# Depthwise products in three mixed-size steps on disjoint array tiles, eight accumulating banks, edge lines over DRAM

## Chip, cores, metric

The kernel runs on all 8 cores of one Trainium2 chip, an image of the batch on each; nothing is exchanged between cores. The time is the device time of the slowest core in microseconds.

## What is computed

Input x is 8 x 32 channels x 384 x 384 in float32. Four layers run one after the other, each of the form x = x + conv(groupnorm(x)), with 16 groups of two channels:

```
x = x + dynamic_depthwise(gn(x), L0 weights)   # 3x3, one kernel per image and channel
x = x + conv(sign(gn(x)), sign(W))             # 3x3, dense, 32 -> 32 channels
x = x + dynamic_depthwise(gn(x), L2 weights)
x = x + dynamic_depthwise(gn(x), L3 weights)
# dynamic_depthwise: pooled mean -> relu(p @ w1 + b1) @ w2 + b2 -> 32 kernels of 3x3
```

## The kernel before, in words

An image lies in SBUF as `y`: each of the 128 partitions holds one position of an 8 x 16 phase grid (8 rows of phases in pairs, so that 32 partitions are two rows of 16 columns, a "block"), and along the partition 32 channels of 48 x 24 = 1152 elements. A 3x3 depthwise convolution then is a product with a banded 128 x 128 matrix per channel: an output block of 32 partitions takes from its own block and the two beside it (cyclically, with a move by one image row across the seam), and from 20 lines of neighbours that lie outside the patch, the "halo", plus lines of constants that take off the mean and mend the border.

The three depthwise layers are numbered d = 0, 1, 2, and the dense layer stands between d = 0 and d = 1. In a depthwise layer TensorE makes 96 "banks" of 384 columns: 32 channels in 8 rounds of 4, three thirds each, so 12 banks a round. `center_products` (L1057 on) makes the 12 products of a bank, one block row `q` after the other, three output blocks each, every one a 32 x 32 tile of the array (`tile_product`, L1053-1055); `halo_products` adds four more tiles of one array row. So all matrix work of the depthwise layers bears line L1054. The loop in `depthwise` runs 5 steps for 4 banks: in each step the four array rows work on different banks, and row q of a bank waits (`rows_done`) until the row before it has ended on that bank. float32 products are two passes each in the trace. Six PSUM banks accumulate; banks 6 and 7 hold statistics, taps and tables.

ScalarE and VectorE take turns to move pairs of banks back into `y` (L646, L896, L899); in d = 1 ScalarE moves all, and VectorE makes statistics (L906). In d = 0 ScalarE also makes the signs of the finished channels (L657), which GpSimd (and SyncE for the last two pairs) writes to DRAM for the dense layer (`write_signs`, L461). VectorE makes the weights of the next round (`center_weights` L786/L794, `halo_weights` L803/L810) from taps that `first_weights` scales (L861 to L867).

The halo buffer has 8 slots, one for each round; block row `ROWS[u]` of a slot carries the lines of channel u of the round. It is filled by `copy_halos` (L410), from x in d = 0 and by copies from `y` within SBUF in d = 1 and 2, in two sets a layer (`SETS`), half of the copies issued by SyncE and half by GpSimd, constants by SyncE (L494). GpSimd then clears the strips at the image's side (`mend`, L576) and releases TensorE. SyncE's queue in order: loads of x with the first halo set amid them, the second set, reads of the signs, halos of d = 1, halos of d = 2, stores of the result.

A layer starts with statistics, `layer_taps` (L1030 to L1050: products of 128 x 128 and 32 x 128 tiles with filler products `turn_over`, L1025), and `first_weights`.

Of the kernel before, what the change touches and what calls it, by code (L numbers as in the profile page):

```python
# [27 lines left out]
HID = 128  # L28
# [26 lines left out]
BANKS = 6  # L55
ROWS = (1, 2, 3, 0)
W_CHUNKS = 2

# [5 lines left out]
LEFT, RIGHT, CORNERS, CONSTS, MORE_CONSTS = 0, 1, 2, 18, 3  # L64
# [21 lines left out]
A_W = ROUNDS * N * 4  # L86
CENTER_BYTES = ROUND_CH * 3 * SUBS * 4
W_BYTES = CENTER_BYTES + P * 4
# [21 lines left out]
M_HALO_TX = M_HALO + 3 * R  # L110
# [3 lines left out]
NEAR_HALO = NEAR_CENTER  # L114
MASKS = M_NEAR + NEAR_HALO + P
# [4 lines left out]
def halo_lines():  # L120

    lines = {}
    for r in range(R):
        lines[4 * r + LEFT] = (r, -1)
        lines[4 * r + RIGHT] = (r, S)
    for n, at in enumerate(((-1, -1), (-1, S), (R, -1), (R, S))):
        lines[4 * n + CORNERS] = at
    return lines


def const_lines():

    patch = np.indices((G, WS))
    top, bottom, left, right = patch[0] == 0, patch[0] == G - 1, patch[1] == 0, patch[1] == WS - 1
    out = np.indices((R, S))
    above, below, first, last = out[0] == 0, out[0] == R - 1, out[1] == 0, out[1] == S - 1
    tap = np.indices((3, 3))
    all_taps = np.ones((3, 3))  # L140
    kinds = [(np.ones((G, WS)), np.ones((R, S)), -all_taps),
             (top, above, tap[0] == 0), (bottom, below, tap[0] == 2), (left, first, tap[1] == 0),
             (right, last, tap[1] == 2),
             (top & left, above & first, -1.0 * ((tap[0] == 0) & (tap[1] == 0))),
             (top & right, above & last, -1.0 * ((tap[0] == 0) & (tap[1] == 2))),
             (bottom & left, below & first, -1.0 * ((tap[0] == 2) & (tap[1] == 0))),
             (bottom & right, below & last, -1.0 * ((tap[0] == 2) & (tap[1] == 2)))]
    return {4 * n + CONSTS if n < 4 else 4 * (n - 4) + MORE_CONSTS: kind for n, kind in enumerate(kinds)}


def shape_constants():
# [11 lines left out]
    for p in range(P):  # L163
        a, x = p % 2, p % SUBS // 2
        ty = np.zeros((3, 3, 2), np.float32)
        near = np.zeros((2, 3, S), np.float32)
        for to in range(3):
            for b in range(2):
                dy = a - b - 2 * (to - 1)
                if abs(dy) <= 1:  # L170
                    ty[dy + 1, to, b] = 1.0
                    near[b, to] = np.abs(np.arange(S) - x) <= 1
# [62 lines left out]
def block_of(c):  # L235

    return ROWS[c % ROUND_CH]

# [986 lines left out]
```

## Time and profile before

| | us |
|---|---|
| runs | 712.68, 702.14, 702.68; median 702.68 |
| profiled execution | 700.36, span of its slowest core 698.3 |
| other cores' spans | 689.9 to 697.3 |
| TensorE busy | 524.0 (75%) |
| VectorE, ScalarE, GpSimd busy | 321.1, 229.3, 154.8 |

The stages of the slowest core, read off the chain of waits: the first product of d = 0 at 92.7 us, its last about 237; the dense layer's products from about 272 to 362; d = 1 from 399 to 541; d = 2 from 555 to 691. Engine names: PE is TensorE's matmuls, PEld its weight loads, DVE VectorE, ACT ScalarE, POOL GpSimd, SPq the queue of SyncE.

### The profile page before, as it was taken

Reading aid. Unit: us, or ns where it says so; the run is one execution under the profiler, and the core shown is the slowest. Engines: PE = TensorE matmul, PEld = TensorE weight load, DVE = VectorE, ACT = ScalarE, POOL = GpSimd, SP = SyncE. Lnnn points to the kernel's source line nnn. Section 1 sums busy time; section 2 is a strip of 40 time slices with the busy share of each in tenths; the row PEclk is TensorE's granted clock in tenths of the full one; section 3 lists DMA queues with packets and bytes.
Section 4 is the critical chain, followed back from the end, with each engine's and each line's share of the span. In section 5 each row is a group of like instructions: output and inputs, shape, how many; then the busy total and the mean of one; then the engine's idle time right before and its main releaser. Section 6 shows DMA issues by size and latency. Waiting matters only on the chain.

```text
span 698.3 us, 24187 instructions; the slowest of 8 cores (689.9 to 698.3 us)
## 1 busy us (share of the span) xinstructions
PE 524.0 (75%) x10984; PEld 235.2 (34%) x10984; DVE 321.1 (46%) x881; ACT 229.3 (33%) x447; POOL 154.8 (22%) x171
## 2 busy tenths in 40 slices
PE   0000699999999724676465879999999999999995
PEld 0000444444344312443233523333333533333331
DVE  4532672222222100878899755555554653322221
ACT  3454501444424611366566012322232011111110
POOL 9500101000000001466668802004100410000000
PEclk9999989999979866889796879999999699999998
DMA  8997720111611439999911631004100414443434
GB/s 249 276 305 257 226 86 12 40 39 40 67 41 43 57 44 130 120 127 122 118 40 27 95 117 45 3 3 58 33 3 3 67 48 161 158 158 148 159 146 146
DMA packets 49213, 70.11 MB, mean 100 GB/s; under 512 B 33939, under 2 KB 37398, under 8 KB 48726
## 3 DMA queue, kind: packets, MB, share of 16 engines
q1 hardware_dynamic: 40640, 52.71, 31.3%
q0 software_dynamic: 7456, 15.04, 9.7%
q8 instruction: 86, 1.41, 0.9%
q10 hardware_dynamic: 1014, 0.82, 0.4%
q14 instruction: 17, 0.14, 0.1%
HBM read 32.53 MB, written 23.99 MB: 81 GB/s over the span
## 4 chain that ended last, share of the span: by engine, by line
PE 64%; DMA 13%; SPq 13%; DVE 4%; issue 3%; ACT 2%; POOL 1%; ACTq 0%; DVEq 0%
PE acc L1054 58%; SPq L480 7%; DMA arena<-signs 6%; SPq L410 4%; PE acc L1169 3%; DMA signs<-arena 3%; SPq L494 2%; DMA arena<-arena 2%; PE acc L1025 2%; DMA y<-x 1%; DVE shared L945 1%; DMA arena<-y 1%; DVE arena L961 1%; DVE y L975 1%; POOL arena L456 1%
## 5 line engine op out<-in xcount | busy, mean ns | idle before, releaser
L1054 PE MATMUL acc<-y,arena 32*32 32x384 f32 (+1 forms) x6912 | 397.5, 500 | 0.9 <-DVE arena L794 0.8
L1054 PE MATMUL acc<-arena 32*32 32x384 f32 x2304 | 250.6, 503 | 19.3 <-PE acc L1054 8.5
L646 ACT ACTIVATE y<-acc 128x768 f32<-128x768 f32 x96 | 77.8, 810 | 326.4 <-PE acc L1054 326.4
L1054 PEld LDWEIGHTS acc<-y,arena 32*32 32x32 f32 x6912 | 138.0, 104 | 97.3 <-ACT y L646 30.2
L1025 PE MATMUL acc<-b_sb,cst 128*128 128x288 f32 x126 | 47.1, 535 | 89.3 <-DMA y<-x 73.9
L1169 PE MATMUL acc<-arena,wd 128*32 128x384 fp8e4 (+2 forms) x1344 | 61.8, 349 | 51.7 <-DMA arena<-arena 46.6
L1054 PEld LDWEIGHTS acc<-arena 32*32 32x32 f32 x2304 | 45.1, 103 | 163.4 <-PE acc L1054 135.7
L906 DVE BATCH_NORM_STATS2 shared<-y 128x6 f32<-128x384 f32 x96 | 48.9, 551 | 65.1 <-ACT y L646 65.1
L896 DVE TENSOR_SCALAR_CACHE_REDUCE y<-acc 128x768 f32<-128x768 f32 x24 | 23.0, 957 | 96.2 <-PE acc L1054 96.2
L1025 PEld LDWEIGHTS acc<-b_sb,cst 128*128 128x128 f32 x126 | 31.2, 257 | 102.1 <-issue 79.7
L899 DVE COPY y<-acc 128x768 f32<-128x768 f32 x24 | 23.0, 957 | 87.8 <-PE acc L1054 87.8
L1169 PEld LDWEIGHTS acc<-arena,wd 128*32 128x32 fp8e4 x1344 | 37.4, 107 | 76.3 <-DMA arena<-arena 48.2
L600 POOL TENSOR_TENSOR y<-arena,y 128x1536 f32<-128x1536 f16 x18 | 57.2, 3210 | 10.5 <-DVE arena L961 10.4
L710 ACT ACTIVATE arena<-acc 128x768 f16<-128x768 f32 x48 | 36.2, 814 | 70.5 <-PE acc L1169 37.8
L961 DVE STREAM_TRANSPOSE arena<-arena 128x1536 f32<-128x1536 f32 x12 | 34.4, 2865 | 44.6 <-ACT arena L710 44.6
L410 POOL DMA_DIRECT2D arena<-y x64 | 35.0, 556 | 88.7 <-ACT y L646 88.1
L945 DVE BATCH_NORM_STATS2 shared<-y 128x6 f32<-128x192 f32 x156 | 41.6, 344 | 10.3 <-POOL y L600 9.7
L657 ACT ACTIVATE arena<-y,neg_mean 128x1152 fp8e4<-128x1152 f32 (+2 forms) x36 | 39.2, 1142 | 0.6 <-DMA signs<-arena 0.2
L827 DVE BATCH_NORM_STATS2 shared<-y 128x6 f32<-128x384 f32 x45 | 22.0, 545 | 34.2 <-DMA y<-x 34.1
L461 POOL DMA_DIRECT2D signs<-arena x14 | 7.7, 548 | 124.2 <-ACT arena L657 124.2
L576 POOL TENSOR_SCALAR arena<-arena,cst 128x96 f32<-128x96 f32 (+2 forms) x12 | 15.7, 1391 | 72.5 <-DMA arena<-y 52.0
L634 ACT ACTIVATE arena<-y 128x1152 f32<-128x1152 f32 x15 | 17.4, 1162 | 28.4 <-DMA y<-x 28.4
(83 smaller groups left out, 303.5 us busy)
## 6 DMA issues: line engine op xcount, KB each, us to landing
y<-x SPq DMA_DIRECT2D x60, 288.0 KB, 13.5
out<-y SPq DMA_DIRECT2D x56, 288.0 KB, 3.2
arena<-signs SPq DMA_DIRECT2D x10, 500.0 KB, 11.7
arena<-arena POOLq DMA_DIRECT2D x12, 375.0 KB, 4.8
signs<-arena POOLq DMA_DIRECT2D x14, 312.5 KB, 2.6
out<-y SPq DMA_DIRECT2D x24, 96.0 KB, 2.0
arena<-consts SPq DMA_DIRECT2D x8, 216.0 KB
arena<-arena POOLq DMA_DIRECT2D x12, 124.2 KB, 5.3
```

The lines of the kernel that those rows point to most:

```text
L410: eng.dma_start(halo[line:line + (count - 1) * line_step + 1:line_step, first:end, to:to + size], of[source:source + (count - 1) * step + ...
L480: sp.dma_start(y_in(0)[s:P:BLOCKS, chans, cols], x.rearrange("p c g w -> p c (g w)")[SUBS * s:SUBS * (s + 1), chans, cols])\
L600: nc.gpsimd.tensor_tensor(to, add, to, ALU.add).then_inc(pool_added, 1)
L646: nc.scalar.activation(to, of, ACT.Identity, accum_out=sums[:, g, k:k + 1] if d == 0 else None)\
L657: last = nc.scalar.activation(to, of, ACT.Sign, bias=neg_mean[:, g:g + 1], saturate=False)
L710: nc.scalar.activation(to.rearrange("p (b x) n -> p b x n", b=2), acc[:, 2 * t:2 * t + 2, 0:KN].rearrange("p b (x n) -> p b x n", n=HN), A ...
L906: last = nc.vector.bn_stats(pair_stats[:, c // 2 % 2, odd, k, :], y_out(1)[:, c + odd, k * KN:(k + 1) * KN])
L945: last = nc.vector.bn_stats(dense_stats[:, c, w, :], y[:, c, w * WN:(w + 1) * WN])
L961: nc.vector.transpose(d_in_pairs[n % D_SLOTS], d_stage_pairs).then_inc(d_turned, 1)
L1025: nc.tensor.matmul(acc[:, 0, 0:C * TAPS], ones, b2_sb[:], start=True, stop=True)
L1054: return nc.tensor.matmul(acc[SUBS * col:SUBS * (col + 1), n % BANKS, cols], weights, moving, tile_position=(SUBS * row, SUBS * col), **flags)
L1169: last = nc.tensor.matmul(acc[SUBS * i:SUBS * (i + 1), t, done * HN:(done + count) * HN], wd[:, dx + 1, a], source, start=dx == 0, stop=dx ...
```

## The change

Each bank is made in three steps. `own_half` makes two products of 64 x 64 tiles: blocks 0 and 1 onto themselves, blocks 2 and 3 onto themselves. `other_half` makes four of 32 x 32 (block 0 to 3, 1 to 2, 2 to 1, 3 to 0), and `halo_products` four of 32 x 32 (array rows 2, 3, 0, 1 to output blocks 0, 1, 2, 3). The ten tiles of the three steps cover the array's sixteen 32 x 32 places once each. A step of the loop issues `own_half` of bank n, `other_half` of n - 1, `halo_products` of n - 3; `other_half` waits until both of its bank's own products have ended, `halo_products` until the four others have. Eight banks accumulate; taps and tables go to SBUF (`w2_sb`, `row_table`, `pooled`), and statistics to banks that the products have not yet reached. The channel sums for the signs are one 128 x 128 product a round in unused columns of a bank (`sign_sums`) instead of sixteen small ones.

A halo slot now holds three channels (8 lines each for each output block, so 32 x 4 block lines), or two in the last four; a layer has 12 slots in a ring of 8, in three sets. In d = 0 they are read from x as before. In d = 1 and 2 the edge lines of `y` are written to DRAM (`write_edges`, five batches of 8 transfers) and read back (`read_halos`, 12 or 8 transfers a set), all by SyncE. Strips of zeros in the DRAM tensors are written by GpSimd at the start. The top rows' signs of the last two pairs are written by ScalarE's queue right behind their computation, not by SyncE's.

```diff
-BANKS = 6
-ROWS = (1, 2, 3, 0)
+BANKS = 8
+OUTPUTS = ((0, 1, 3), (0, 1, 2), (2, 3, 1), (2, 3, 0))
+HALO_BLOCK = (2, 3, 0, 1)
...
-SETS = [(0, 0, 2), (0, 2, ROUNDS), (1, 0, 2), (1, 2, ROUNDS), (2, 0, ROUNDS // 2), (2, ROUNDS // 2, ROUNDS)]
+SETS = [(0, 0, 4, None), (0, 4, 8, None), (0, 8, 12, (0, 3)),
+        (1, 0, 2, None), (1, 2, 8, None), (1, 8, 12, (1, 3)),
+        (2, 0, 4, (1, 6)), (2, 4, 8, (1, ROUNDS)), (2, 8, 12, (2, 3))]
+EDGES = [(1, 0, 6), (1, 6, C), (2, 0, 12), (2, 12, 24), (2, 24, C)]
...
+        def write_edges(eng, number, done):
+            d, first, end = EDGES[number]
+            for side in range(2):
...
+                for a in range(2):
+                    eng.dma_start(edges[d - 1][2 * (1 + a) + side:2 * (R + 1):4, first:end, to:to + size],
+                                  y_in(d)[source + a:P:SUBS, first:end, start:start + size])\
                         .then_inc(done[number], 16)
...
+        def read_halos(eng, number, done):
+            d, first, end, _ = SETS[number]
+            at = ring(d, first)
+            for u in range(SLOT_CH if first < FULL_SLOTS else 2):
...
+                for c in range(BLOCKS):
+                    line = SUBS * HALO_BLOCK[c] + CHANNEL_LINES * u
+                    eng.dma_start(halo[line:line + CHANNEL_LINES, at:at + end - first],
+                                  edges[d - 1][4 * c:4 * c + CHANNEL_LINES, chans]).then_inc(done[number], 16)
...
             sp.wait_ge(strips_clear, 1)
-            for number in (2, 3):
-                constant_lines(number)
-                if number == 2:
-                    wait_added(sp, UNITS - 1, 0)
-                    wait_added(sp, UNITS - 1, 1)
-                copy_halos(sp, SP_BLOCKS, number, sp_halos)
-            for number in (4, 5):
-                wait_rounds(sp, 1, SETS[number][2])
-                copy_halos(sp, SP_BLOCKS, number, sp_halos)
+            constant_lines(1)
+            wait_added(sp, UNITS - 1, 0)
+            wait_added(sp, UNITS - 1, 1)
+            sp.wait_ge(edges_clear, 64)
+            write_edges(sp, 0, edges_out)
+            later_halos(3)
+            write_edges(sp, 1, edges_out)
+            later_halos(4)
+            later_halos(5)
+            write_edges(sp, 2, edges_out)
+            wait_rounds(sp, 1, 6)
+            write_edges(sp, 3, edges_out)
+            later_halos(6)
+            wait_rounds(sp, 1, ROUNDS)
+            write_edges(sp, 4, edges_out)
+            later_halos(7)
...
+            pair_means(ROUNDS - 1, 0)
             for g in (PAIRS - 2, PAIRS - 1):
-                pair_mean(g)
+                stage_free(g)
                 signs_of(g, slice(0, top)).then_inc(top_ready, 1)
+                act.wait_ge(top_ready, g - PAIRS + 3)
+                write_signs(act, g, slice(0, PLANE // 2), sign_out_top)
...
+            def product(n, ins, outs, weights, moving, **flags):
+                at, to = SUBS * ins.start, SUBS * outs.start
+                cols = flags.pop("cols", slice(0, KN))
+                return nc.tensor.matmul(acc[to:SUBS * outs.stop, n % BANKS, cols], weights[at:SUBS * ins.stop],
+                                        moving[at:SUBS * ins.stop], tile_position=(at, to), **flags)
+            def own_half(d, n):
...
+                for half in range(2):
+                    blocks = slice(2 * half, 2 * half + 2)
+                    product(n, blocks, blocks, weights, y_in(d)[:, c, k * KN:(k + 1) * KN], start=True, stop=False)\
+                        .then_inc(own_done, 1)
+            def other_half(d, n):
...
+                pe.wait_ge(own_done, 2 * (d * LAYER_BANKS + n + 1))
...
+                for block in range(BLOCKS):
...
+                    to = OUTPUTS[block][2]
+                    product(n, slice(block, block + 1), slice(to, to + 1), weights,
+                            y_in(d)[:, c, first + cols.start + move:first + cols.stop + move],
+                            cols=cols, start=False, stop=False).then_inc(cross_done, 1)
...
-                for step in range(5 * (LAYER_BANKS // 4) + 3):
-                    for q in range(BLOCKS):
...
+                for step in range(LAYER_BANKS + 3):
+                    if step < LAYER_BANKS:
+                        own_half(d, step)
+                    if 1 <= step <= LAYER_BANKS:
+                        other_half(d, step - 1)
+                    if step >= 3:
+                        n = step - 3
+                        if d == 0 and n >= ROUND_BANKS and n % ROUND_BANKS == 2 * SUMS_AT:
+                            sign_sums(n // ROUND_BANKS - 1, n % BANKS)
+                        halo_products(d, n)
```

`halo_products` waits for `cross_done` of its bank and makes its four products with `stop=True`; `first_weights` scales all 32 channels' taps at once, where it did the first four ahead of the rest.

## Rows read from the trace of the kernel before

**Rows 1.** The page's head, and the two dies' spans and clocks.

```profile
span 698.3 us, 24187 instructions; the slowest of 8 cores (689.9 to 698.3 us)
...
die 0 (median of its cores): 694.8 us, clock 0.921
die 1 (median of its cores): 694.0 us, clock 0.919
```

**Rows 2.** The page: chain by engine; the costliest group; landing of stores.

```profile
PE 64%; DMA 13%; SPq 13%; DVE 4%; issue 3%; ACT 2%; POOL 1%; ACTq 0%; DVEq 0%
...
L1054 PE MATMUL acc<-y,arena 32*32 32x384 f32 (+1 forms) x6912 | 397.5, 500 | 0.9 <-DVE arena L794 0.8
...
out<-y SPq DMA_DIRECT2D x56, 288.0 KB, 3.2
```

**Rows 3.** Chain of waits, pieces as start, length, what: layers 0 and 2.

```profile
120.22 4.51 PE acc L1054 x98
...
137.14 4.51 PE acc L1054 x98
...
592.40 5.44 PE acc L1054 x116
...
608.99 5.43 PE acc L1054 x116
```

**Rows 4.** Busy us of PE, PEld, DVE, ACT, POOL; clock, DMA share, GB/s: d = 0; a round of d = 1, 2.

```profile
96.00:238.00 142.00, 135.14 (x3245) 58.26 (x3236) 43.14 (x131) 57.25 (x104) 10.86 (x15) 0.96 0.21 42
441.40:458.00 16.60, 16.12 (x397) 5.98 (x387) 8.98 (x27) 4.86 (x6) 0.00 (x0) 1.00 0.01 3
592.30:608.90 16.60, 16.11 (x384) 5.99 (x384) 5.17 (x14) 2.43 (x3) 0.00 (x0) 1.00 0.37 146
```

**Rows 5.** Timeline of TensorE's matmuls: start, us, group; steps in layer 2.

```profile
603.39 0.53 PE L1054 MATMUL acc<-arena 32*32 32x384 f32 x4
603.42 0.57 PE L1054 MATMUL acc<-y,arena 32*32 32x384 f32 x9
603.74 0.50 PE L1054 MATMUL acc<-arena 32*32 32x384 f32 x4
...
604.79 0.53 PE L1054 MATMUL acc<-arena 32*32 32x384 f32 x4
```

**Rows 6.** Timeline of TensorE between products of differing tile sizes, clock 0.5.

```profile
85.75 1.32 PE L1045 MATMUL acc<-b_sb,cst 32*128 32x288 f32 x2
87.00 1.33 PE L1025 MATMUL acc<-b_sb,cst 128*128 128x288 f32 x2
...
89.17 1.65 PE L1025 MATMUL acc<-b_sb,cst 128*128 128x288 f32 x3
...
87.00 0.50 PEld L1025 LDWEIGHTS acc<-b_sb,cst 128*128 128x128 f32 x2 [0.76 <-issue]
...
88.70 1.78 PEld L1025 LDWEIGHTS acc<-b_sb,cst 128*128 128x128 f32 x4
```

**Rows 7.** Chain of waits where the signs leave for the dense layer.

```profile
243.05 9.07 DMA signs<-arena
252.93 0.80 SPq L461
253.78 9.21 DMA signs<-arena
```

**Rows 8.** Timeline of SyncE's queue, then chain, where d = 1 starts.

```profile
377.59 5.73 SPq L494 DMA_DIRECT2D arena<-consts  x8
383.42 17.89 SPq L410 DMA_DIRECT2D arena<-y  x16
...
406.69 8.62 PE acc L1054 x96
```

**Rows 9.** Columns of rows 4: DMA while copying halos, and while loading x.

```profile
392.00:396.00 4.00, 4.00 (x9) 2.29 (x9) 1.75 (x9) 0.23 (x1) 4.00 (x8) 0.50 0.95 109
...
60.00:64.00 4.00, 0.00 (x0) 0.00 (x0) 1.71 (x4) 2.82 (x6) 0.00 (x0) 1.00 0.35 115
```

More of the change, by code:

```diff
@@ L113 @@
 NEAR_CENTER = 2 * ROUND_CH * 3 * S
-NEAR_HALO = NEAR_CENTER
-MASKS = M_NEAR + NEAR_HALO + P
+PHASES = SLOT_CH + ROUND_CH - 1
+NEAR = NEAR_CENTER + 2 * PHASES * S
+MASKS = M_NEAR + NEAR
 C_LINES = C_MASKS + MASKS
 C_ALL = C_LINES + N
[L120 to L127, printed above, removed]
-    return lines
[L131 to L148, printed above, removed]
@@ new lines, in halo_lines, with const_lines @@
+def halo_lines(c):
+    return {2 * k + side: (2 * c - 1 + k, S if side else -1) for side in range(2) for k in range(ROW_LINES)}
+def const_lines(c):
+    patch = np.indices((G, WS))
+    left, right = patch[1] == 0, patch[1] == WS - 1
+    out = np.indices((2, S))
+    first, last = out[1] == 0, out[1] == S - 1
+    tap = np.indices((3, 3))
+    lines = [(np.ones((G, WS)), np.ones((2, S)), -np.ones((3, 3))),
+             (left, first, tap[1] == 0), (right, last, tap[1] == 2)]
+    if c in (0, BLOCKS - 1):
+        edge, outputs, taps = (patch[0] == 0, out[0] == 0, tap[0] == 0) if c == 0 else \
+            (patch[0] == G - 1, out[0] == 1, tap[0] == 2)
+        lines += [(edge, outputs, taps),
+                  (edge & left, outputs & first, -1.0 * (taps & (tap[1] == 0))),
+                  (edge & right, outputs & last, -1.0 * (taps & (tap[1] == 2)))]
+    return lines
@@ L869, in pick_halo_taps @@
[L869 to L877 removed]
             def first_weights(d):
                 dve.wait_ge(taps_ready, d + 1)
[L881 to L890 removed]
+                link(nc.vector.tensor_tensor(taps[:, :, 0:TAPS], by_tap,
+                                             rstd[:].unsqueeze(2).to_broadcast([P, C, TAPS]), ALU.mult))
@@ L1097, in halo_products @@
                 for number in range(len(SETS)):
[L1098 removed]
+                    first = SLOT_CH * SETS[number][1]
+                    if (SETS[number][0], first // ROUND_CH * ROUND_BANKS + first % ROUND_CH) == (d, n):
                         pe.wait_ge(halos_done, 2 * (number + 1))
[L1100 to L1105 removed]
@@ new lines, in halo_products, with sign_sums @@
+                for to in range(BLOCKS):
+                    block = HALO_BLOCK[to]
+                    product(n, slice(block, block + 1), slice(to, to + 1),
+                            w_halo[n // ROUND_BANKS % W_CHUNKS][:, c % ROUND_CH],
+                            halo[:, ring(d, place(c)[0]), k * KN:(k + 1) * KN], start=False, stop=True)\
+                        .then_inc(acc_full[n % BANKS], 1)
+            def sign_sums(r, bank):
+                wait_rounds(pe, 0, r + 1)
+                nc.tensor.matmul(acc[:, bank, KN:KN + 2 * THIRDS], ones,
+                                 sums[:, 2 * r:2 * r + 2, :].rearrange("p w k -> p (w k)"),
+                                 start=r == ROUNDS - 1, stop=r == ROUNDS - 1).then_inc(sums_ready, 1)
```

450 lines of the change are left out of this document (225 added, 225 removed).

## The prediction

> **What bounds it now.** I read the spans first [rows 1]: both dies stand at the same clock, so core 4 may be taken as it is. The profiled execution took 700.36 us, its span 698.3 and 2.1 around it; the median of the runs is 2.3 above it. The chain of waits puts 64% of the span on TensorE, nearly all of it on line L1054, the depthwise products [rows 2]. Three layers of 96 banks are 288 banks. In layer 2 the chain's pieces repeat after 608.99 - 592.40 = 16.59 us for 12 banks, 1.382 us a bank; in layer 0, with the small sign sums between, after 16.92, 1.410 a bank [rows 3]. In the same stretches no other engine comes near: VectorE is busy 8.98 us of a round's 16.60 in layer 1, ScalarE 57.25 of 142 in layer 0 (6.8 a round), while the matmuls fill all but half a microsecond of a round at full clock [rows 4].
>
> What is one step made of? In the timeline [rows 5] thirteen products (four halo tiles, nine others) start within 0.1 us on four array rows, some 0.008 apart (nine last 0.57, one about 0.50), the second pass of the same tiles follows 0.35 later, and its records end about 0.50 after that. Then the array waits: the next group of four starts at 604.79, 1.40 after the last. So tiles of equal size do run side by side, and a bank's 1.382 us is not streaming but the wait for the row before. Two passes take 0.35 and some 0.32 of streaming; the rest is the end of the pipeline and the hand-over. This is what the change attacks: its own, other and halo products belong to three different banks and to disjoint places of the array.
>
> **The term that decides: 64 x 64 beside 32 x 32.** The kernel before never puts two tile sizes beside each other within a depthwise layer. It does so at a layer's start [rows 6]. Two passes of 32 x 128 start at 85.75 and last 1.32 together; the last pass of such a pair is a record of 0.69 (the three passes of 1.65 at 89.17, less two steps of 0.48), so it starts at about 86.39. The first weight load of the following 128 x 128 product, which waits for no other engine ("issue"), starts at 87.00: 0.61 after that pass and 0.07 before its record ends. Between products of one size the loads follow each other at 0.48 (four in 1.78 less the last one's 0.34) and run ahead of the passes. So a change of size cost 0.13 us of waiting, and the two passes after it last 1.33, against 0.48 + 0.69 = 1.17, another 0.16 for weights that nothing hides, both at the 1.2 GHz clock. The same pair of rows stands at the start of all three layers.
>
> At the 2.4 GHz clock I bound the cost of a group that must end before the other size begins by the depthwise records themselves: 0.35 to the second pass, whose record is 0.50 with its group's stagger and 0.48 alone, less the 0.07 of rows 6: 0.76 for the two own products, and 0.05 more for the other two steps' eight, which start 0.008 apart, 0.81. With own products as one group and the two steps of 32 x 32 as the other, a bank takes 1.57, say 1.58, where it took 1.382. The lower end is that the change of size costs nothing but the order: four passes of 0.32 are 1.28; the upper end, with 64 wide weights and the full 0.13 at each change, 1.70. I take 1.58, as rows 6 show the wait in full. Layers 1 and 2: 192 x 0.20 = +38 us. Layer 0: 96 x (1.58 - 1.41) = +16, and a third size for the sign sum once a round, about 0.6 more each time, +5. **Sum +59.**
>
> The Trainium skill (TensorEngine Tiling (Array Packing), Key Properties) says the same as a rule: changing the tiling mode, not just the tile, drains TensorE. By it all 288 banks hold two drains; the trace agrees with it where a 128 x 128 product follows a 32 x 128 one. What rows 6 cannot show is a change between tiles that don't overlap, and that is the fast rival's room.
>
> **The other parts.** *The load.* Between SyncE's pixel loads stand the first constants and halos. Constants become 4 transfers instead of 8, each 0.7 us of queue as in rows 8 (5.73 for 8): -2.9. Their bytes grow from 0.44 to 1.18 MB (32 lines, 8 slots, 4.6 KB), SyncE's half of the set from 0.37 to 0.88, GpSimd's by 0.3, and its four zero strips are 2560 pieces of 100 bytes. Some 1.5 MB at 293 GB/s or so would be 5; the 60 to 64 stretch with its DMA share of 0.35 [rows 9] can take part. +4, ends 0 and +10.
>
> *First weights.* All 32 channels are scaled ahead of the first weights, several operations on 288 elements in place of 36, while the copies for halo taps go. These are short vector operations, about 0.2 us more each: +2 for three layers, ends 0 and +4.
>
> *Signs' top rows.* The chain holds two writes one behind the other, 9.07 and 9.21 us [rows 7]: SyncE, which must first see the first one landed, issues the last two pairs' rows only at 252.93. ScalarE will issue them at about 242, so they go beside the first. -9, ends -10 and 0; the next bound is the read of the last signs itself, which stays.
>
> *Start of layer 1.* SyncE's queue holds 5.73 for constants and 17.89 for 16 copies, and the products that need them start at 406.69, with a first piece of 8.62 at a fallen clock instead of 5.44 [rows 8]. Now: 4 constants 2.9, 8 writes at 0.62 = 5.0, landing 3.2 (as stores, rows 2), 12 reads 7.4, landing 3.2, mending 1.6: from 377.6 to about 401. The own products start at about 399, and three steps later the halo is there. -5, ends -6 and 0. The GpSimd queue loses its 32 copies here and has only to mend, so nothing queues behind it.
>
> *The second set of layer 1* is new on the path: SyncE writes the edges of 26 channels (2.4 MB) behind the first reads, waits for their landing, reads 2.65 MB, and GpSimd mends. Issues alone are 12.4 us, landings 6 and mending 3: 396 + 21 = 417 and whatever the bytes add. At the 109 GB/s that the copies within SBUF had at a share of 0.95 [rows 9] writing and reading are 46 us, to 450; as DRAM traffic at the stores' 146 GB/s for a share of 0.37 [rows 4] they are 13, to about 423. Channel 6 is bank 14, its halo due at 399 + 17 x 1.58 = 426. +3, ends 0 and +25. Later sets have three rounds or more, 50 us, of room; SyncE's stores in layer 2 wait behind the third set's reads for some 10 us, off the path.
>
> Sum: 59 + 4 + 2 - 9 - 5 + 3 = +54 on 700.4, which is 754, 756 by the median. **I forecast 755.** This case's own range is 725 to 785.
>
> **Rivals.** *All three steps run side by side (faster).* Against rows 6 one can say that 32 x 128 lies within 128 x 128, while the new tiles never overlap; thirteen products of four rows do run together [rows 5]. Then a place is taken anew every two passes, 0.65 us, and a round of banks could take 7.8. Other engines step in: in layer 1 VectorE's 8.98 a round [rows 4]; in layer 0 ScalarE with its signs, 6.8; in layer 2 the stores, 16.6 x 0.37 = 6.1 of DMA and the edges. With 8.3, 9.3 and 8.3 in place of 16.9, 16.6 and 16.6 eight rounds save 8 x 24.2 = 194 us. The second set of layer 1 is then late by 13 (due at 410), and the other parts give -8: 700 - 194 + 13 - 8 = 511; hand-over at 0.8 us a bank in two layers adds up to 30. About 535, 505 to 590. It decides as soon as a changed tile size need wait only for its own place.
>
> *The change of size costs only order* (neither): 1.28 to 1.42 a bank. Streaming saved, tails and weights hidden: 288 x 0 to -0.1, with the other parts 670 to 720, likeliest 695.
>
> *The edges are late (slower still).* Its place is the second set of layer 1, its price the 25 us above, its point 426; 780 with the forecast's banks, and nothing in the first case changes its sign. Where banks are fast it costs 20 to 40 and does not undo them.
>
> **Chances.** Forecast, with the late edges in it, 0.58; side by side 0.33; order only 0.09. The measurement tells apart about 2%, 14 us either way. Faster by more: 0.33 and a third of 0.09, 0.36. Slower: 0.57, the forecast less 0.01 for its lowest end. Within: 0.07, what is left. Both signs are likely and lie far apart, so the range that holds 8 in 10 must reach into the fast case: 530 to 790, leaving out its fastest part and the latest edges; the likeliest case alone is 725 to 785.
>
> **What would show it.** The round in the chain of waits: about 19 us says the drain, 8 to 10 says side by side, 16 to 17 the middle. In the timeline: own products and the following 32 x 32 weight load start 0.7 to 0.8 apart if the array drains, and within 0.3 if not. Layer 1's first product at about 399 and no stop near its bank 14; a wait of L1054 on GpSimd's mending there is the late edge. The two 9 us writes before the dense layer side by side. If the array does not drain between disjoint tiles, all of the forecast is wrong by 200 us.

## The result, and the profile after

The changed kernel takes 881.1 us (879.56 to 881.7), the kernel before beside it 704.07; the ratio is 1.2522 [1.2478, 1.2566]. The forecast of 755, with a range from 530 to 790, had the direction and missed the size by 126 us.

The page of the changed kernel (head, engines, chain by engine and line) and the two dies:

```profile
span 879.4 us, 16772 instructions; the slowest of 8 cores (866.3 to 879.4 us)
...
PE 590.1 (67%) x7288; PEld 185.2 (21%) x7288; DVE 323.5 (37%) x845; ACT 227.5 (26%) x447; POOL 139.7 (16%) x133
...
PE 54%; DMA 21%; SPq 14%; DVE 4%; POOL 3%; issue 2%; ACT 1%; DVEq 0%; ACTq 0%
PE acc L1134 50%; SPq L531 7%; DMA edges<-y 6%; DMA arena<-edges 5%; DMA arena<-signs 4%; SPq L429 3%; DMA arena<-arena 2%; PE acc L1241 2%; DMA y<-x 2%; DMA signs<-arena 2%; POOL y L681 2%; SPq L443 1%; DVE arena L1038 1%; SPq L543 1%; SPq L463 1%
```

```profile
die 0 (median of its cores): 874.2 us, clock 0.905
die 1 (median of its cores): 872.9 us, clock 0.903
```

Against [rows 2] TensorE's share of the chain fell from 64% to 54% and DMA's rose from 13% to 21%: products are not all of it. The stages on the slowest cores, first to last product:

| | before | after | span gained |
|---|---|---|---|
| load: to the first product | 92.7 | 134.5 | +41.8 |
| d = 0 | 143.8 | 161.5 | +17.7 |
| its last product to the dense layer's last | 125.8 | 131.4 | +5.6 |
| to the first product of d = 1 | 36.8 | 37.6 | +0.8 |
| d = 1 | 142.0 | 235.0 | +93.0 |
| gap | 14.2 | 11.7 | -2.5 |
| d = 2 | 135.2 | 159.9 | +24.7 |

The tail behind the last product is 7.8 in both, so this is all of 879.4 - 698.3 = 181.1.

**The banks** are as forecast. Chain of waits, d = 0 and d = 2 (start, length, what; L1195 is the sign sum, the 128 x 128 product of channel sums):

```profile
185.88 0.32 PE acc L1195 x2
186.20 19.91 PE acc L1134 x224
206.11 0.32 PE acc L1195 x2
...
720.81 9.28 PE acc L1134 x86
```

A round of d = 0 takes 206.11 - 185.88 = 20.23 us where [rows 3] had 16.92. A bank takes 1.597 us, read in d = 2 from one copy out of the banks to another 64 banks later; twelve are 19.16, so the sign sum, a third tile size, takes 1.07 a round, where about 0.6 was forecast. TensorE's timelines in d = 2, matmuls, then weight loads (start, length, group, [idle before]):

```profile
780.65 1.31 PE L1134 MATMUL acc<-y,arena 64*64 64x384 f32 x8
781.47 0.53 PE L1134 MATMUL acc<-arena 32*32 32x384 f32 x4
781.79 0.49 PE L1134 MATMUL acc<-y,arena 32*32 32x384 f32 x4
781.81 0.50 PE L1134 MATMUL acc<-arena 32*32 32x384 f32 x4
782.25 1.32 PE L1134 MATMUL acc<-y,arena 64*64 64x384 f32 x8
```

```profile
780.65 0.19 PEld L1134 LDWEIGHTS acc<-y,arena 64*64 64x64 f32 x4 [0.63 <-issue]
781.44 0.12 PEld L1134 LDWEIGHTS acc<-y,arena 32*32 32x32 f32 x4 [0.60 <-issue]
...
782.24 0.20 PEld L1134 LDWEIGHTS acc<-y,arena 64*64 64x64 f32 x4 [0.62 <-issue]
```

One bank runs from 780.65 to 782.25. Within the 32 x 32 group the passes start 0.3 apart, but the small weights come 0.79 after the large ones and the large ones 0.80 after the small: whichever size is next, its first load stands idle for 0.60 to 0.63 us and waits for no other engine ("issue"), though it goes to places that none of the products just before it occupies.

**Start of d = 1.** Chain of waits, then the first halo products behind TensorE's two stops (in brackets the idle time before them and what ended it):

```profile
450.28 20.50 DMA edges<-y
...
487.24 33.31 DMA edges<-y
...
524.55 42.97 DMA arena<-edges
567.61 3.73 POOL arena L645 x2
571.39 128.08 PE acc L1134 x1476
```

```profile
487.98 1.50 PE L1134 MATMUL acc<-arena 32*32 32x384 f32 x8 [17.54 <-issue]
...
571.39 1.50 PE L1134 MATMUL acc<-arena 32*32 32x384 f32 x8 [57.76 <-POOL arena L645]
```

TensorE has own products to make from 465.0 to 470.4 and then stops until 488, makes banks until 513.6 and stops until 571.4: 17.5 + 57.8 = 75.3 us in which it waits for halos. The kernel before had such a stop too, a short one:

```profile
406.69 0.86 PE L1054 MATMUL acc<-arena 32*32 32x384 f32 x4 [3.80 <-POOL arena L576]
```

Busy times of PE, PEld, DVE, ACT, POOL, then clock, DMA share and GB/s, while the second batch of edges is written and while it is read back:

```profile
496.00:512.00 16.00, 16.00 (x210) 3.75 (x202) 6.78 (x20) 4.05 (x5) 0.00 (x0) 1.00 0.26 59
525.00:540.00 15.00, 0.00 (x0) 0.00 (x0) 0.00 (x0) 0.00 (x0) 0.00 (x0) 0.50 0.51 59
```

Of the eight writes of a batch four take four lines each (the others one), and a quarter of the 16 DMA engines is busy; the reads are of eight lines and keep half busy. In these two windows neither passes 59 GB/s, where the copies of [rows 9] reached 109. The Trainium skill (DMA: Bandwidth & Descriptors, in the section "Why a DMA increments its semaphore by 16 and not by 1") says that a transfer is dealt to the largest number of engines up to 16 that divides the outer dimension of both sides; shares of 0.26 and 0.51 for four and eight lines agree with that.

**Load.** Timeline of SyncE's queue:

```profile
1.66 47.01 SPq L531 DMA_DIRECT2D y<-x  x48
48.72 8.93 SPq L543 DMA_DIRECT2D arena<-consts  x4
57.69 29.19 SPq L429 DMA_DIRECT2D arena<-x  x16
86.92 28.25 SPq L531 DMA_DIRECT2D y<-x  x24
115.21 12.01 SPq L429 DMA_DIRECT2D arena<-x  x16
```

Four constants take 8.93 us of queue where the forecast gave 2.9, sixteen halo transfers 29.19 amid the loads and 12.01 behind them. From the landing of the last load to the first product it is 14.9 us (119.7 to 134.5) as against 15.1 before (77.6 to 92.7): all of the 41.8 is the load.

**Signs.** Timeline of SyncE's queue ahead of the dense layer:

```profile
303.96 10.99 SPq L523 DMA_DIRECT2D arena<-signs  x4
315.00 1.56 SPq L512 DMA_DIRECT2D signs<-arena  x2
325.06 3.40 SPq L523 DMA_DIRECT2D arena<-signs  x2
```

ScalarE's queue has taken the top rows, and still SyncE reads, writes (L512) and reads again, and the chain holds two landings, 9.33 from 304.88 (the top rows, written) and 9.72 from 314.51 (signs, read). Behind them the copies that double the signs (arena<-arena) hold the chain for 10.31 and 11.53 us, where they took 5.39 and 5.57 before; no run shows why.

### The profile page after: what moved, and what is told of

Its sections match the earlier page's. It is cut to its first block, busy times and chain, and to the rows that moved or that the text cites. A ratio compares the mean times of both kernels' runs of the same rounds, so it can differ in the third digit from the quotient of the medians.

```text
span 879.4 us, 16772 instructions; the slowest of 8 cores (866.3 to 879.4 us)
## 1 busy us (share of the span) xinstructions
PE 590.1 (67%) x7288; PEld 185.2 (21%) x7288; DVE 323.5 (37%) x845; ACT 227.5 (26%) x447; POOL 139.7 (16%) x133
## 4 chain that ended last, share of the span: by engine, by line
PE 54%; DMA 21%; SPq 14%; DVE 4%; POOL 3%; issue 2%; ACT 1%; DVEq 0%; ACTq 0%
PE acc L1134 50%; SPq L531 7%; DMA edges<-y 6%; DMA arena<-edges 5%; DMA arena<-signs 4%; SPq L429 3%; DMA arena<-arena 2%; PE acc L1241 2%; DMA y<-x 2%; DMA signs<-arena 2%; POOL y L681 2%; SPq L443 1%; DVE arena L1038 1%; SPq L543 1%; SPq L463 1%
## 5 line engine op out<-in xcount | busy, mean ns | idle before, releaser
L1134 PE MATMUL acc<-y,arena 32*32 32x384 f32 (+2 forms) x3456 | 464.0, 499 | 2.7 <-DVE arena L880 2.7
L1134 PE MATMUL acc<-arena 32*32 32x384 f32 x2304 | 245.4, 498 | 79.0 <-POOL arena L645 57.8
L1134 PEld LDWEIGHTS acc<-y,arena 32*32 32x32 f32 (+1 forms) x3456 | 101.2, 113 | 358.4 <-issue 351.5
L1102 PE MATMUL acc<-b_sb,cst 128*128 128x288 f32 x126 | 43.8, 506 | 132.1 <-DMA y<-x 117.0
L1241 PE MATMUL acc<-arena,wd 128*32 128x384 fp8e4 (+2 forms) x1344 | 58.4, 337 | 62.5 <-DMA arena<-arena 52.8
L645 POOL TENSOR_SCALAR arena<-arena,cst 128x192 f32<-128x192 f32 (+2 forms) x18 | 24.0, 1426 | 354.6 <-DMA arena<-edges 346.7
L1102 PEld LDWEIGHTS acc<-b_sb,cst 128*128 128x128 f32 x126 | 29.3, 240 | 143.5 <-issue 121.3
L1241 PEld LDWEIGHTS acc<-arena,wd 128*32 128x32 fp8e4 x1344 | 35.5, 104 | 85.6 <-DMA arena<-arena 57.5
L512 POOL DMA_DIRECT2D signs<-arena x14 | 7.8, 559 | 142.2 <-ACT arena L745 142.2
L429 POOL DMA_DIRECT2D arena<-x x48 | 25.9, 542 | 15.3 <-DMA edges<-arena 14.0
```

The lines of the kernel that those rows point to most:

```text
L429: eng.dma_start(halo[line:line + CHANNEL_LINES * (count - 1) + 1:CHANNEL_LINES, at:at + end - first, to:to + size], x.rearrange("p c g w - ...
L1102: nc.tensor.matmul(acc[:, 0, 0:C * TAPS], ones, b2_sb[:], start=True, stop=True)
L1134: return nc.tensor.matmul(acc[to:SUBS * outs.stop, n % BANKS, cols], weights[at:SUBS * ins.stop], moving[at:SUBS * ins.stop], tile_positio ...
L1241: last = nc.tensor.matmul(acc[SUBS * i:SUBS * (i + 1), t, done * HN:(done + count) * HN], wd[:, dx + 1, a], source, start=dx == 0, stop=dx ...
```

## The experiments

Theory: the array drains (ends what it holds before it takes the next product) at each change of tile size, also between places that don't overlap (banks), and halo traffic in small transfers does the rest (load and d = 1). The rivals are named with each run. Times with a ratio and its interval are medians of four runs; the others are of a single run, with the kernel before at 703 to 710 beside them. A step's lag is the number of banks by which it follows its bank's first step. The time of a bank, where it is not read off a round, is taken from the copies out of the banks, over the 64 banks in the middle of a layer.

**One size** ([64 x 64] as two steps of four 32 x 32; four steps, at lags 0, 1, 2, 4):

```diff
-                for half in range(2):
-                    blocks = slice(2 * half, 2 * half + 2)
-                    product(n, blocks, blocks, weights, ..., start=True, stop=False).then_inc(own_done, 1)
+                for block in range(BLOCKS):
+                    to = block ^ away
+                    product(n, slice(block, block + 1), slice(to, to + 1), ..., start=not away, stop=False)
```

> The changed kernel with its own products of 64 x 64 made as two steps of four 32 x 32 tiles each (own block, then partner block), so that all four steps have one tile size and still cover the sixteen places once; lags 0, 1, 2, 4 banks. Theory (the array drains at every change of tile size): the stop goes, a bank takes 0.7 to 0.9 us in place of 1.597; the layer of the last stage, 159.9 us from first to last product, falls to 75 to 90, the first layer's 161.5 to 75 to 95, the whole to 690 to 730. Rival (the hand-over between steps of a bank, not the size, paces it): with four steps and sixteen reports instead of ten a bank stays at 1.4 to 1.7 us and the last layer at 135 to 165, the whole at 860 to 900.

Measured: 758.2 us, 123 less than the changed kernel. Chain of waits, d = 0:

```profile
155.13 11.22 PE acc L1136 x297
166.68 11.31 PE acc L1136 x298
```

A round takes 166.68 - 155.13 = 11.55 us, 0.96 a bank with its share of the sign sum, where two sizes took 20.23: sixteen products instead of ten, in 57% of the time. Beside the size only the number of steps and their distances changed, and distance alone is worth nothing while sizes alternate (two banks behind, below). So the change of size is shown to be what costs. The layers and the whole fell less than expected, as the stops for halos stayed or grew. The last layer, 132 us long, is no longer bound by TensorE alone:

```profile
611.27 4.22 PE acc L1136 x85
615.49 15.16 issue
630.65 19.56 PE acc L1136 x484
```

Window inside the stop and after it:

```profile
620.00:640.00 20.00, 9.35 (x268) 7.26 (x271) 2.09 (x7) 1.62 (x2) 2.60 (x2) 0.61 0.50 118
```

A second stop, of 10.30 us, follows at 685.10. The DMA engines stand at a share of 0.50 again. I read it so that the halo sets of d = 2, which the slow banks had covered, come late when banks are fast; no run takes them away to show it.

**Both** (one size, and edges copied from `y` straight to the halo lines in SBUF, half by SyncE and half by GpSimd; neither DRAM tensors nor strips):

```diff
-                read_halos(sp, number, sp_halos)
+                copy_halos(sp, SP_OUTPUTS, number, sp_halos)
```

> As the one-size kernel, and the halos of layers 1 and 2 copied straight within SBUF, by SyncE and GpSimd half each (36 transfers each a set of one or two lines), with no edge lines and no zero strips in DRAM. Theory (the writes of edges, the wait for them and the reads on one queue are what layer 1 waits for): layer 1, 235 us from first to last product in the changed kernel, falls by 80 to 120 against the one-size kernel's; whole 560 to 620. Rival (the number of lines, not the way over DRAM, is what takes the time): less than 40 us better than the one-size kernel. Without the strips the first product comes 5 to 15 us earlier than at 134.5 if their 2560 small pieces were in the loads' way, and at 134 if not.

Measured: 719.2 us, 39 less than one size, which is the rival's figure. d = 1 takes 156.8 instead of 195.5, but still stops for 42 us (437 to 479), now while some 70 small copies a set are issued. The way over DRAM costs less than I had put on it. What is left would then be the layout, which needs each edge line in pieces of a few partitions, whichever way they go: piped, below, has the layout of the kernel before and stops in d = 1 for 4.1 us at most. The first product comes at 123.0, with the strips gone.

**Two queues** (the read-back split between SyncE and GpSimd):

```diff
-                for c in range(BLOCKS):
+                for c in outputs:
```

> The changed kernel, but GpSimd issues the reads of two of the four blocks' halo lines, SyncE the other two; the two halves reach different partitions halves. Theory (a transfer of 8 lines runs on 8 engines and into few SBUF ports, 59 GB/s, so that a second stream into the other half adds): the reads of the second set of layer 1, 47 us, take 25 to 35, and the whole is 15 to 35 us faster than 881. Rival (the DMA engines themselves, or DRAM, are the bound): within 8 us of 881.

Measured: 861.6 us, 19.5 less. Windows while the second set is read (columns as above) and the chain:

```profile
520.00:525.00 5.00, 0.00 (x0) 0.00 (x0) 0.00 (x0) 0.00 (x0) 1.19 (x3) 0.50 1.02 124
530.00:540.00 10.00, 0.00 (x0) 0.00 (x0) 0.00 (x0) 0.00 (x0) 0.00 (x0) 0.50 0.61 83
```

```profile
487.83 29.77 DMA edges<-y
...
520.64 28.71 DMA arena<-edges
```

With a second queue all engines are busy at first (1.02 instead of 0.51) and the set lands in 31 us instead of 47. So it was not memory that held the read-back down to 59 GB/s but the engines that one queue's small transfers reach. The stops stay long, as the writes ahead still go by one queue (29.77 us to their landing).

**Strips late** (the zero strips behind GpSimd's halo transfers instead of first):

> The changed kernel, but the zero strips of the DRAM edge tensors are written by GpSimd after the loads, from another zeroed buffer, and its input halo copies no longer wait for them. Theory (the strips' 2560 pieces of 100 bytes slow the loads at 16 to 24 us): the first product at 124 to 130 instead of 134.5, the whole 4 to 10 us faster. Rival (the first halo set and constants alone, on few engines, hold the loads): within 3 us.

Measured: 872.2 us; first product at 126.3, 8.2 earlier, as the theory had it. The 2560 pieces of 100 bytes cost 8 us of a load that they lie beside.

**Constants last** (`constant_lines(0)` moved behind the loads of x):

> The changed kernel with the four constant transfers issued behind the last pixel loads instead of before the first halo set. Theory (1.18 MB into eight lines a block, few ports, hold the loads behind them): the first product 8 to 15 us earlier than 134.5, though the first halo may now come late and cost part of it back. Rival (the constants run beside the loads and only take their queue time, 8.93): 0 to 8 us earlier.

Measured: 875.4 us; first product at 124.8, 9.7 earlier, but the whole only 5.7 less: d = 0 takes 163.2 instead of 161.5, and the second halo set's 16 transfers now 22.3 us of queue instead of 12.0.

**A lighter first set** (the first halo set of four slots split in two, so that only two slots' lines stand amid the loads):

> The changed kernel with the first input halo set split in two of two slots each; the second goes behind the last pixel loads on SyncE, so SyncE's 16 transfers amid the loads move half the lines. Theory (those transfers of three lines, on few engines, hold the queue in front of the last loads: 29.19 us of queue for 192 rows): their stretch falls to 14 to 18, the first product from 134.5 to 122 to 128. Rival (the total of halo bytes in the load phase is what counts, whoever issues them): 132 or more.

Measured: 876.4 us; first product at 129.8. The first 16 halo transfers take 19.7 us of queue instead of 29.2, but the loads behind them 34.1 instead of 28.3: over half is given back. The 4.7 us lie between the theory and the rival.

**Thin reads** (the d = 0 halo transfers of the first two sets cut to 48 columns; this kernel leaves out most of the halo data, and only its time says anything):

```diff
+                    size = THIN if number < 2 else size
```

> The changed kernel, but the halo transfers of its first two sets (amid and behind the loads of x) move 48 of each line's 1152 columns: the same number of transfers, a twenty-fourth of their bytes; the halo lines are left short of data by that. SyncE's transfers took 29.2 us for the first 16 and 12.0 for the second, where 16 issues alone take about 10. Theory (their bytes, on few engines at a time, are the largest part of the 41.8 us by which the first product comes late): first product at 107 to 117 us instead of 134.5, 855 to 865 us in all. Rival (the bytes lie beside the loads of x; it is the issues, the constants and the strips): first product at 128 to 134, 872 to 881.

Measured: 859.6 us; first product at 108.3, 26.2 earlier. The bytes of the halo lines weigh most. But the cut takes away nearly all of them, also those that the kernel before had read in its load, so that 26.2 is an upper bound for their part in the 41.8. Timeline of SyncE's queue:

```profile
1.67 41.28 SPq L533 DMA_DIRECT2D y<-x  x48
43.00 4.90 SPq L545 DMA_DIRECT2D arena<-consts  x4
47.93 22.66 SPq L431 DMA_DIRECT2D arena<-x  x16
```

The first loads of x are through 5.7 us sooner, since GpSimd's halo transfers had lain beside them. The 16 issues amid the loads still take 22.7 us with hardly a byte to move, where 16 behind the loads take 12.0.

**Strips late and constants last together:**

> Strips late and constants last in one: the zero strips are written behind GpSimd's halo transfers, and the first constants behind SyncE's loads of x. Alone they brought the first product 8.2 and 9.7 us forward. If they are separate parts of the 41.8 us, together 16 to 18: first product at 117 to 119, 862 to 868 us in all. If both only made room for the same transfers, 10 to 12: first product at 123 to 125, 870 to 875.

Measured: 866.5 us; first product at 115.1, 19.4 earlier. The two parts add up, 8.2 + 9.7 = 17.9, and a little more. With the 26.2 of the thin reads this is 45.6, more than 41.8: the three overlap in the same DMA time, or part of the 26.2 was in the kernel before too.

**Grouped** (two banks' own products, then two banks' other and halo products: half as many changes of size):

```diff
-                for step in range(LAYER_BANKS + 3):
+                for step in range(0, LAYER_BANKS + 4, 2):
...
+                        own_half(d, step + 1)
```

> The changed kernel with two banks' own products together, then two banks' other and halo products: the tile size changes twice in two banks instead of four times. Theory (each change of size costs a drained array, 0.11 to 0.15 us with the uncovered weights, and streaming cannot overlap across it): 0.76 + 0.65 for two banks' own products and 0.82 + 0.65 for the others, 2.88 for two, 1.42 to 1.46 a bank in place of 1.597; last layer 138 to 144 instead of 159.9. Rival (what is waited for is the own products' report): no change of the bank's time, 1.6.

Measured: 858.5 us. Timeline of TensorE in d = 2:

```profile
780.99 1.96 PE L1134 MATMUL acc<-y,arena 64*64 64x384 f32 x12
...
783.98 1.96 PE L1134 MATMUL acc<-y,arena 64*64 64x384 f32 x12
```

Two banks take 2.99 here, and the middle banks 1.46 each instead of 1.597, as the theory had it. That is one change of size less for each bank, worth 0.13 us. That this is the 0.13 of the wait in [rows 6] may be chance, as the clock there was half. It also says what a change costs beside the 0.13: two of them are 0.27, and a bank of two sizes takes 0.6 to 0.8 us more than one of one size. The rest, 0.4 to 0.5 us by this estimate, would be that the groups of the two sizes stream one after the other, where one size lets them run side by side.

**Halos two banks behind instead of three:**

> The changed kernel with halo products two banks behind instead of three. Theory (the drain at each change of size paces the banks, and every wait on an earlier bank is long met): a bank stays at 1.597, the last layer at 159 to 161, the whole within 4 us of 881. Rival (the reports of the other products matter): the bank rises by 0.1 or more, the whole by 25 or more.

Measured: 885.1 us, d = 2 in 158.5, the same 1.597 a bank. While sizes alternate, a third bank of distance buys nothing.

**Piped** (the kernel before with its halos, queues and layout, but eight banks, tables in SBUF, and one-size products issued four array rows at a time at lags 0, 1, 2, 4):

```diff
-                for step in range(5 * (LAYER_BANKS // 4) + 3):
...
+                for step in range(LAYER_BANKS + LAGS[-1]):
+                    for q, lag in enumerate((0,) + LAGS[:-1]):
+                        if lag <= step < LAYER_BANKS + lag:
+                            center_products(d, step - lag, q)
```

> The kernel before with its halo buffer, its copies and its queues, but its products in the order of the one-size run: four steps of four disjoint 32 x 32 tiles (own block, next, previous, halo), lags 0, 1, 2, 4 banks, eight accumulating banks, tables in SBUF, channel sums as one product a round. Theory (the kernel before lost its time on the wait for the row before it; tiles of one size need not wait): the halo takes one array row's four places, so a place is taken five times in four banks, 0.81 us a bank at least, and I expect 0.85 to 1.0: layers of 85 to 100 us in place of 143.8, 142.0 and 135.2, the whole 570 to 620. Rival (DMA of halos and stores, or the engines that empty the banks, hold the layers): 630 to 690.

> The kernel of the piped run again (halos and queues of the kernel before, one-size products with lags 1, 2, 4), timed against the kernel before. Both theories of the bank expect what the single look gave: 636 us, 630 to 645, ratio about 0.90, and 1.14 us a bank in the last layer.

Measured: 635.7 us in a single run, and 633.7 (631.4 to 638.1) in four, ratio 0.9013 [0.8919, 0.9107]. It beats both kernels: what was good in the change (eight banks, steps of different banks on disjoint places) without what cost (two sizes, edge lines in small pieces). Chain of waits, d = 0, then d = 2:

```profile
146.29 13.71 PE acc L1070 x333
160.32 13.71 PE acc L1070 x338
...
511.53 109.75 PE acc L1070 x2718
```

A round of 14.03 against the 16.92 of [rows 3]; but d = 2 takes 109.75 / 96 = 1.14 us a bank, 1.11 to 1.12 in its middle, against the 0.85 to 1.0 that I had expected. The 635.7 lies in the rival's range, though not for its reason: in d = 2 TensorE waits for no other engine. The next runs ask what holds the bank.

**Halos of four banks together**, and the same **turned** (the sixteen products in turn over rows and columns):

> The piped kernel (all 32 x 32, halo buffer and copies of the kernel before) with the halo products of four banks issued together, two steps after the last of the four has its centre steps: they then cover all sixteen places once, as the centre steps cover twelve. Theory (in the piped kernel each bank's halo takes four places of one array row that the next own products are already in, and the queue waits in order, so a bank takes 1.137 us where places alone would allow 0.81): a bank at 0.85 to 1.0 us, the last layer 82 to 98 us instead of 109.2, the whole 590 to 615 against 635.7. Rival (hand-over or the engines that empty the banks): bank at 1.1 or more, whole 625 to 650.

> As the grouped version of piped (halo products of four banks together, lags up to 6), but the sixteen products of such a group go in turn over the four array rows and four columns (bank n's column 0, bank n+1's next, and so on) instead of four on one row, then four on the next. Theory (products that follow each other on one array row hold each other up, as by rows with 1.42 us a bank showed): the group of 16 takes about the 0.70 us of the one-size version instead of 1.2, a bank 0.88 to 1.0 instead of 1.20, last layer 85 to 96, 600 to 620 us. Rival (places taken five times for four banks and the waits between groups set it, in whatever order the halos go): 1.15 to 1.25 a bank, 645 to 660.

Measured: 656.7, ratio 0.9297 [0.9237, 0.9356], and 658.1, ratio 0.9333 [0.9298, 0.9368]; 1.20 and 1.18 us a bank in d = 2. Both theories fell. Emptying the banks is little of it: in turned, TensorE's waits for ScalarE in d = 2 sum to 4.9 us, 0.05 a bank.

**Row by row, and longer lags:** the twelve centre products of a step by array row with lags 2, 3, 5; the same with 2, 4, 6; and piped's own order with 2, 4, 6.

> As piped, but a step issues its twelve centre products row by row, the row that the last halo group took coming last, with lags 2, 3, 5 instead of 1, 2, 4. The halo products of a bank stand on all four places of one array row, so over four banks each place is taken five times; at the 0.70 us a turn that the one-size version of the change showed this is 0.875 us a bank. Theory (turns of places: in the issue order of piped a product that waits for the halo group's place holds up those behind it): 0.88 to 1.0 a bank, last layer 85 to 96 us instead of 109, 600 to 620 us in all. Rival (the reports or waits between steps set the pace, whatever the order): 1.10 to 1.16 a bank, 630 to 645.

> As by rows, with lags 2, 4, 6: two banks between any step and the next on the same bank, so that a product made late on the halo's row is long done when its successor asks. Theory that what is left above 0.875 is the wait of a step for the late product of the step before: 0.88 to 0.92 a bank unless emptying the banks holds it up (a bank has then only two steps to be emptied in). Rival: emptying binds, 1.2 or more a bank with PE waiting for ACT or DVE.

> Piped in its own issue order with lags 2, 4, 6. If the latency between the steps of one bank sets piped's 1.14 us, this falls to 0.9 to 1.0; if the order in front of the halo's places does, it stays at 1.10 to 1.16.

Measured: 714.1, ratio 1.0148 [1.0064, 1.0231]; 808.9; 834.3. Row by row a bank takes 1.42 us in d = 1 and 1.44 in d = 2, which is about the kernel before's 1.382, where three products of a row also follow each other. By rows has eight banks too, so it is not the eight banks by themselves that make piped fast. With lags to 6 TensorE waits for ACT or DVE to empty banks, 119 and 137 us in all. Theory fell in all three; the rival's "emptying binds" held in the second, and in the third, whose expectation had not named it, it hid what was asked.

**Spread** (one halo product behind each group of four centre products):

```diff
+                        if n >= 0:
+                            halo_tile(d, n, (2, 0, 1)[q])
```

> As piped, but the four halo products of a bank are not issued one behind the other: one goes behind each group of four centre products and one at the end, each onto the place that was taken longest ago. Theory (neighbours on one row): 0.80 to 1.0 a bank instead of 1.14, last layer 77 to 96 us, 590 to 620. Rival (place turns in order of issue): 1.10 to 1.20, 630 to 645.

Measured: 632.9 us, ratio 0.8993 [0.8961, 0.9024]; 1.09 us a bank in d = 2 where piped has 1.11 to 1.12, and the whole like piped within what can be told. The neighbours on a row are not the cause of more than some 0.02 to 0.03.

Several of these expectations rest on a number that was misread: "0.70 us a turn" took a piece of 4.17 us of the one-size version's chain, with 104 products on it, for six banks. A piece of the chain counts only the products that the chain passes through. The same stretch as a window (matmuls, weight loads, clock, DMA share, GB/s) has all of them:

```profile
659.72:663.89 4.17, 4.17 (x128) 2.77 (x128) 1.00 0.47 186
```

128 products are four banks of sixteen products in two passes, 1.04 us each. The whole round above says 0.96 with the sign sum; in d = 1 of "both" a bank takes 0.84 us (485.4 to 500.5) to 0.92 (502.6 to 539.5). The layout of the kernel before takes twelve of the sixteen places five times for four banks, which by these figures would be 1.05 to 1.15 us a bank (an estimate). Piped has 1.11 to 1.12 and spread 1.09. So piped stands at about the pace of its places, and there may have been little for an order of issue to find; none of the runs measures a turn by itself, so this is argued and not shown. Why a turn is 0.84 to 0.96 when two passes stream for some 0.65 stays open.

## Why the prediction was right or wrong

*What bounds it, and the decisive term: right.* 1.58 a bank was forecast, 1.597 measured; "round about 19 us" is 20.2 with the sign sum, and the two loads are 0.79 and 0.80 apart, as the prediction said they would be if the array drains. Layer 2 has, less a stop of 3.7, +21.0, and layer 1 by its banks 96 x (1.597 - 1.382) = +20.6, where the term was +19 each. Layer 0 has +17.7 for +21, and there luck had a part: a round costs 3.31 more, 23 in seven, but the kernel before had lost 6.0 in one of its own. Its chain, and a window in it (columns as in [rows 4]):

```profile
187.92 2.45 PE acc L1054 x40
190.37 1.31 issue
...
210.87 4.51 PE acc L1054 x98
```

```profile
196.00:200.00 4.00, 4.00 (x84) 1.27 (x60) 0.00 (x0) 0.99 (x4) 0.00 (x0) 0.50 0.02 4
```

This round took 210.87 - 187.92 = 22.95 us, with an idle 1.31 and behind it a granted clock of 0.50; the changed kernel has no such round. What the Trainium skill says (TensorEngine Tiling (Array Packing), Key Properties: changing the mode, "not just tile", drains TensorE), this trace shows, and for places that don't overlap too. The fast rival, at 0.33, is refuted for this kernel; its price was too good as well, since even with one size a round takes 11.55 us, not 7.8.

*Load, +4 (0 to +10): failed.* It measured +41.8; of the first weights' +2 nothing is seen, neither here (15.1 before, 14.9 now) nor in the gap before d = 2 (14.2, 11.7). The bytes were counted (some 1.5 MB more), and let in at 293 GB/s; 41.8 us for 1.5 MB are 36. Amid the halo transfers of the load the window of the changed kernel (columns as above) reads:

```profile
72.00:80.00 8.00, 0.00 (x0) 0.00 (x0) 1.72 (x4) 2.60 (x4) 0.00 (x0) 1.00 0.54 77
```

The DMA engines are half idle while the loads of x wait in the same queue. The runs split it: the halo lines' bytes at most 26 us, the constants' place 9.7, the strips 8.2, overlapping in part. The share of 0.35 in [rows 9] was taken for free room, and it was the mark of just such transfers.

*Signs' top rows, -9 (-10 to 0): failed.* The stage is 5.6 longer. The first landing of [rows 7] is of the top rows; the second is not, as SyncE had issued both pairs' top rows at 242.37. Between the two landings it read signs and issued the rest of the last pairs' rows, and it is those that the 9.21 was. They still go by SyncE (L512), behind a read, so there was no wait for the change to take away.

*Start of d = 1, -5 (-6 to 0): failed.* From the first constant to the first halo group [rows 8] had 406.7 - 377.6 = 29.1 us; it is now 488 - 443 = 45, +16. The issues were priced high enough (5.4 us for 8 writes, forecast 5.0; 4.0 for 12 reads, forecast 7.4). The landing was not: 3.2 us was taken from stores of 32 lines each, and the first batch of edges, 0.55 MB, landed 20.5 us after its last issue began.

*Second set of d = 1, +3 (0 to +25): failed, and the largest.* The mechanism, the place and the point (bank 14) are those of the rival "the edges are late"; its price was bounded at 25 and is a stop of 57.8. The upper bound took the 109 GB/s at a share of 0.95 of [rows 9] for the slowest that such traffic can be. But those copies came from two queues and many transfers at once; one queue with four lines or eight a transfer moved 59, and two queues took 16 us off. So of the +93 of d = 1 the halo batches are 71.5 (75.3 less the 3.8 of the kernel before), and the slower banks 20.6.

*Queues.* The prediction found nothing queued behind GpSimd's mending in d = 1, and rightly. It had SyncE's second batch of writes stand behind its first reads, but priced its issue like the first's, at 5.0; it takes 18.8 us (474.87 to 493.7).

*Chances.* 0.57 for slower was not the error; the range was. It was cut at "the latest edges" while three terms of the sum (load, start of d = 1, second set) stood on transfer rates taken from other transfers, and all three erred the same way.

## What to carry to other kernels

Keep one tile size through a stage: disjoint places do not save a bank of mixed sizes from a drain at each change, and one size took 11.55 us a round for what two sizes took 20.23. Price a transfer by the lines that it spans, not by its bytes: look in the windows for the DMA share that such transfers reach alone, and take that rate as the bound. And before a pace is read off a piece of the chain, count the products in its window: the chain itself counts only those that it passes through (104 of 128 here).

## What the runs showed of the hardware that was not expected

Transfers of four lines and fewer held the DMA share at 0.26 and of eight at 0.51, both at 59 GB/s; a second queue brought it to 1.02 and 124. Some 0.55 MB written in groups of four lines and single ones took 25 us from the first issue to the landing, 22 GB/s. When four steps use all sixteen 32 x 32 places in turn, a bank, and with it each place, takes 0.84 to 0.96 us, though the second pass of a product starts 0.35 after the first. A product of 128 x 128 once in twelve banks of smaller tiles cost 1.07 us beside them.
